# A two-layer decoder on one core: when TensorE runs filler products, how an expert layer's tiles leave, where query spills and zero rows stand

**Trace summary.** How to read it: one execution, slowest core, us unless ns; L and a number is a source line. 1 busy time by engine, 2 the same in 40 slices (tenths; PEclk the granted TensorE clock), 3 DMA queues, 4 the chain that set the end, 5 groups by cost and what they waited for, 6 DMA issues and landing times.

```text
span 1512.0 us, 46849 instructions
## 1 busy us (share of the span) xinstructions
PE 1250.1 (83%) x19471; PEld 796.5 (53%) x19471; DVE 991.6 (66%) x2513; ACT 730.2 (48%) x1814; POOL 236.7 (16%) x216
## 2 busy tenths in 40 slices
PE   4888888696479899898994889888988898889755
PEld 3443434285246666666663346634763476357544
DVE  4576676522558777777773678687858785778533
ACT  1323141442156666666661429543944394439334
POOL 2011121123030103131002030004000400030035
PEclk8989998898779999999996999999998999899878
DMA  9700000011440010110003200000000000000031
GB/s 323 286 8 9 17 1 8 9 55 46 157 159 4 11 39 5 26 24 11 11 5 80 53 1 2 4 1 15 3 4 1 14 3 2 1 15 3 4 101 49
DMA packets 56628, 59.27 MB, mean 39 GB/s; under 512 B 27854, under 2 KB 42065, under 8 KB 55265
## 3 DMA queue, kind: packets, MB, share of 16 engines
q1 hardware_dynamic: 51872, 47.82, 10.0%
q0 software_dynamic: 2528, 5.27, 1.1%
q10 hardware_dynamic: 2016, 3.18, 0.6%
HBM read 32.56 MB, written 24.14 MB: 38 GB/s over the span
## 4 chain that ended last, share of the span: by engine, by line
PE 54%; DVE 18%; ACT 11%; issue 8%; SPq 3%; DMA 3%; POOL 2%; ACTq 0%; POOLq 0%; DVEq 0%
PE ps L1159 5%; PE ps L271 5%; PE ps L1169 5%; DVE arena L620 4%; PE ps L1577 4%; PE ps L1185 4%; PE ps L492 3%; DVE arena L1730 3%; ACT arena L1668 3%; PE ps L1209 3%; PE ps L518 3%; DVE arena L1740 2%; PE ps L1632 2%; ACT arena L1678 2%; ACT arena L1279 2%
## 5 line engine op out<-in xcount | busy, mean ns | idle before, releaser
L1321 DVE TENSOR_REDUCE nmax<-ps 128x1 f32<-128x512 f32 x256 | 166.5, 682 | 70.4 <-PE ps L1169 70.4
L1668 ACT ACTIVATE arena<-ps,arena 128x512 f32<-128x512 f32 (+3 forms) x256 | 134.7, 539 | 74.4 <-DVE arena L1730 71.4
L1279 ACT ACTIVATE arena<-ps,nmax 128x512 f32<-128x512 f32 x172 | 118.9, 695 | 70.6 <-DVE nmax L1321 69.8
L1730 DVE TENSOR_REDUCE arena<-ps 128x1 f32<-128x512 f32 (+3 forms) x256 | 115.6, 484 | 15.1 <-PE ps L1592 13.5
L620 DVE TENSOR_REDUCE arena<-ps 128x8 f32<-128x1232 f32 x64 | 88.9, 1437 | 30.6 <-PE ps L480 30.6
L1329 DVE COPY arena<-ps 128x512 f32<-128x512 f32 x128 | 87.2, 682 | 22.5 <-PE ps L1185 22.3
L1740 DVE TENSOR_SCALAR arena<-arena 128x512 f32<-128x512 f32 (+3 forms) x256 | 92.0, 391 | 5.7
L1678 ACT COPY arena<-ps 128x512 f32<-128x512 f32 x160 | 85.9, 597 | 12.5 <-PE ps L1607 12.5
L271 PE MATMUL ps<-identb 128*128 128x512 bf16 x336 | 90.3, 428 | 1.4 <-DVE kcol L754 1.4
L1587 PE MATMUL ps<-arena 64*128 64x384 f32 (+3 forms) x512 | 88.3, 456 | 0.0
L1623 PE MATMUL ps<-arena 128*64 128x128 f32 x1280 | 87.8, 279 | 0.0
(11 more groups left out here) (354 smaller groups left out, 2574.5 us busy)
## 6 DMA issues: line engine op xcount, KB each, us to landing
xs_d<-onehot SPq DMA_DIRECT2D x4, 2560.0 KB, 26.4
cw<-in_cw SPq DMA_DIRECT2D x2, 2048.0 KB, 11.6
rv<-in_rv SPq DMA_DIRECT2D x2, 1536.0 KB, 16.5
late<-in_gw SPq DMA_DIRECT2D x3, 1024.0 KB, 10.6
arena<-gs_d SPq DMA_DIRECT2D x23, 129.0 KB, 2.1
onehot<-q_s SPq DMA_DIRECT2D x96, 8.0 KB
arena<-xs_d SPq DMA_DIRECT2D x23, 64.0 KB, 1.8
xs_d<-arena SPq DMA_DIRECT2D x23, 64.0 KB, 1.6
```

The source lines that it names most:

```text
L1279: nc.scalar.activation(PB[k % 6], ps[:, k % 5, :], ACT.Exp, bias=nmax[:, u:u + 1], accum_out=rsum[:, b % 2, u:u + 1]).then_inc(SD["exp"], 1)
L1321: nc.vector.tensor_reduce(nmax[:, k % NU:k % NU + 1], ps[:, k % 5, :], AX.X, ALU.max, negate=True)\
L1668: ins = nc.scalar.activation(TF["p%d" % (n % 2)][:, h * S + c0:h * S + c1], ps[:, FSB[n % 2][h], c0:c1], ACT.Exp, bias=TF["nmax"][:, k8:k8 ...
L1730: ins = nc.vector.tensor_reduce(TF["nmax"][:, k8:k8 + 1], ps[:, FSB[n % 2][h], c0:c1], AX.X, ALU.max, negate=True)
```

**Timings so far.**

- time, median of 3: 1510.87 us (1509.27 to 1512.24)
- the profiled execution's own time: 1513.77 us
- its span: 1512.0 us
- granted clock of TensorE, mean: 0.93
- busy: TensorE / VectorE / ScalarE / GpSimd: 1250.1 / 991.6 / 730.2 / 236.7 us
- filler products (L271): 336, 90.3 us, 5% of the chain that ended last
- experts of C: first tile's transposition starts: 304.07 us
- experts of G: total count (L1928) starts: 1434.37 us

**Computes.**

```python
# 4 sequences x 512 tokens x 128 features; two decoder layers, pre-norm
A: x += attn(norm(x))            # layer 0, 16 heads
B: x += cross_attn(norm(x), ctx) # 154 context rows per sequence
C: x += top1_moe(norm(x))        # 8 experts, 128 -> 512 -> 128, gelu
D: x += rel_attn(norm(x))        # layer 1, relative keys and values
E: x += cross_attn(norm(x), ctx)
F: x += rms_block: q,k with rotary, 16 query and 4 key heads of 64, causal
G: top2_moe with a capacity      # 8 experts, 128 -> 256 -> 128
   # y_all[m] of the chosen expert, slot = y or xf, weighted by the router's scores
```

**Modification.**

- Filler products: none before the norms of A; elsewhere 4 or 8, then a wait for the norm's variances, then 3 more. New runs of them stand ahead of the masks (6), the experts of C (8), the attention of D (13, paced by the building of its inputs), and the experts of G (10).
- Expert layer C: each row carries its token's number. GpSimd scatters each result tile straight into a table in token order (`y_d`), and four plain loads bring it back. The copies of the weights move from GpSimd to VectorE. SyncE then issues loads only, and a row buffer is released by the result (`yb`) and no more by its transposition.
- D0: the query spill alternates between two buffers, and the small reads of sequence `b-1` are issued in the turn of `b`, half by SyncE and half by ScalarE.
- Counts in both layers run in bf16 (the operands are 0, 1 or small whole numbers).
- G: the zero rows behind each expert's region are written during the last F, five blocks of 128 rows for each expert in place of one after the last count. TensorE waits there for their start rows.
- Expert numbers are read into registers after or ahead of the products that they stood before.

```diff
             ph, g = DH[k]
             return ph, b * per[ph] + g
 
-        FILL = dict(A=(8, 0), B=(14, 0), C=(14, 0), D=(14, 0), E=(14, 6), F=(24, 0), G=(14, 1))
+        FILL = dict(A=(0, 0, 0), B=(8, 0, 3), C=(8, 0, 3), D=(4, 0, 3), E=(8, 6, 3), F=(8, 0, 3), G=(8, 1, 3))
+
+        def pe_warm(n, bank):
+            for _ in range(n):
+                nc.tensor.matmul(ps[:, bank, :].rearrange("p (a n) -> p a n", a=NT), identb[:, :],
+                                 identb[:, :].unsqueeze(1).to_broadcast([P, NT, P]), start=True, stop=True)
 
         def pe_transpose(pe, b, k, src=xn):
             ph, at = turn(k, b)
             s = SH[ph]
 
-            for _ in range(0 if k == "G" and b + 1 < B else 4 if k == "D" and b else FILL[k][0]):
-                nc.tensor.matmul(ps[:, FILL[k][1], :].rearrange("p (a n) -> p a n", a=NT), identb[:, :],
-                                 identb[:, :].unsqueeze(1).to_broadcast([P, NT, P]), start=True, stop=True)
+            n, bank, more = FILL[k]
+            if not (k == "A" or k == "G" and b + 1 < B or k == "B" and b == 0):
+                pe_warm(n, bank)
+                pe.wait_ge(s["var"], turn(k, b, NNORM)[1] + 1)
+                pe_warm(more, bank)
 
             for i in range(NT):
                 pe.wait_ge(s["xn"], at * NT + i + 1)
...
         used[0] = 0
         NC1 = HID1 // P
-        XB = [cut(P) for _ in range(NXB)]
+        XB = [cut(CW) for _ in range(NXB)]
         TC = dict(**{f"xT{z}": cut(P) for z in range(2)}, **{n + str(z): cut(HID1) for n in "hw" for z in range(2)},
                   **{f"y{z}": cut(P) for z in range(4)})
...
-        xs_d = nc.dram_tensor("xs_d", (XROWS, P), F32, kind="Internal").ap()
+        xs_d = nc.dram_tensor("xs_d", (XROWS, CW), F32, kind="Internal").ap()
+        y_d = nc.dram_tensor("y_d", (B * S, P), F32, kind="Internal").ap()
+        cidx = sb("c_idx", [P, 4], mybir.dt.int32)
         mine = lambda a, b: a[:, b * NT:(b + 1) * NT]
...
             if b:
                 pe.wait_ge(SC["slot"], b)
             rank = ps[:, 7, 0:NT * E1]
-            nc.tensor.matmul(rank, c["tri"], mine(oh4, b).rearrange("p i e -> p (i e)"), start=True, stop=False, skip_group_check=True)
+            nc.tensor.matmul(rank, trib, mine(oh4, b).rearrange("p i e -> p (i e)"), start=True, stop=False, skip_group_check=True)
             if b:
...
+            nc.tensor.matmul(ps[:, 0, 0:E1], onesb, carry[:, :], start=True, stop=True).then_inc(SC["count"], 1)
             pe.wait_ge(SC["table"], 1)
...
-            e = hidden(0)
+            hidden(0)
+            e = expert(0)
             for s in range(NS):
                 if s + 2 < NS:
                     flip(s + 2)
-                following = hidden(s + 1) if s + 1 < NS else None
+                if s + 1 < NS:
+                    hidden(s + 1)
                 result(s, e)
-                e = following
+                if s + 1 < NS:
+                    e = expert(s + 1)
 
         def act_C(act):
             nc.scalar.activation(warm[:, 18:19], c["ones"][:, 0:1], ACT.Gelu)
...
+            def weights(s):
+                e = V.value_load(expert4[0:1, s:s + 1], min_val=0, max_val=E1 - 1)
+                if s >= 2:
+                    dve.wait_ge(SC["h"], s - 1)
+                V.tensor_copy(TC[f"w{s % 2}"], cw1[:, bass.ds(e, 1), :].rearrange("p o n -> p (o n)")).then_inc(SC["w1"], 1)
+                return e
+
+            experts = [weights(0), weights(1)]
             copy(0)
             copy(1)
             for s in range(NS):
-                e = V.value_load(expert4[0:1, s:s + 1], min_val=0, max_val=E1 - 1)
+                e = experts.pop(0)
                 if s + 2 < NS:
                     copy(s + 2)
+                    experts.append(weights(s + 2))
                 dve.wait_ge(SC["y"], s + 1)
                 if s >= 4:
                     dve.wait_ge(SC_st[s % 4], 16 * (s // 4))
+                V.tensor_scalar(cidx[:, s % 4:s % 4 + 1], XB[s % NXB][:, P:P + 1], 2.0 * B * S, None, ALU.add)
                 V.tensor_tensor(TC[f"y{s % 4}"], ps[:, 4 + s % 2, 0:P], b2all[:, bass.ds(e, 1), :].rearrange("p o n -> p (o n)"),
                                 ALU.add).then_inc(SC["yb"], 1)
 
         def dve_C_add(dve, ch, b):
 
-            dve.wait_ge(SC_yg[b], 16 * NT)
+            dve.wait_ge(SC_yg[b], 16)
             for z in range(2):
                 t = slice(b * NT + 2 * z, b * NT + 2 * z + 2)
...
             def load(s):
                 r = sp.value_load(rows4[0:1, s:s + 1], min_val=0, max_val=XROWS - P)
                 if s >= NXB:
-                    sp.wait_ge(SC["tx"], s - NXB + 1)
+                    sp.wait_ge(SC["yb"], s - NXB + 1)
                 sp.dma_start(XB[s % NXB], xs_d[bass.ds(r, P), :]).then_inc(SC_ld[s % NXB], 16)
 
-            for s in range(NXB):
+            for s in range(NS):
                 load(s)
+            for z in range(4):
+                sp.wait_ge(SC_st[z], 16 * len(range(z, NS, 4)))
+            for b in range(B):
+                sp.dma_start(YG[:, b * NT:(b + 1) * NT, :], y_d.rearrange("(t p) d -> p t d", p=P)[:, b * NT:(b + 1) * NT, :])\
+                    .then_inc(SC_yg[b], 16)
+
+        def pool_C(pool):
             for s in range(NS):
-                r = sp.value_load(rows4[0:1, s:s + 1], min_val=0, max_val=XROWS - P)
-                sp.wait_ge(SC["yb"], s + 1)
-                sp.dma_start(xs_d[bass.ds(r, P), :], TC[f"y{s % 4}"]).then_inc(SC_st[s % 4], 16)
-                if s + NXB < NS:
-                    load(s + NXB)
-
-        def pool_C(pool):
-            pool.wait_ge(SC["table"], 1)
-            for s in range(NS):
-                e = nc.gpsimd.value_load(expert4[0:1, s:s + 1], min_val=0, max_val=E1 - 1)
-                if s >= 2:
-                    pool.wait_ge(SC["h"], s - 1)
-                nc.gpsimd.tensor_copy(TC[f"w{s % 2}"], cw1[:, bass.ds(e, 1), :].rearrange("p o n -> p (o n)")).then_inc(SC["w1"], 1)
-            for z in range(4):
-                pool.wait_ge(SC_st[z], 16 * len(range(z, NS, 4)))
-            for n in range(NTT):
-                nc.gpsimd.indirect_dma_start(YG[:, n, :], None, xs_d, bass.IndirectOffsetOnAxis(ap=slot4[:, n:n + 1], axis=0))\
-                    .then_inc(SC_yg[n // NT], 16)
+                pool.wait_ge(SC["yb"], s + 1)
+                nc.gpsimd.indirect_dma_start(y_d, bass.IndirectOffsetOnAxis(ap=cidx[:, s % 4:s % 4 + 1], axis=0),
+                                             TC[f"y{s % 4}"], None, bounds_check=B * S - 1, oob_is_err=False)\
+                    .then_inc(SC_st[s % 4], 16)
 
 
         SDq = [sem("s_d_ldq%d" % i) for i in range(2)]
-        SD = {n: sem("s_d_" + n) for n in ("qsp", "kst", "ldk", "ldv", "kp", "kt", "qt", "v", "spill", "ld", "a", "rk", "rv", "sc", "max", "exp", "t", "pta",
+        SDs = [sem("s_d_qsp%d" % i) for i in range(2)]
+        SD = {n: sem("s_d_" + n) for n in ("kst", "ldk", "ldv", "kp", "kt", "qt", "v", "spill", "ld", "a", "rk", "rv", "sc", "max", "exp", "t", "pta",
                                            "ptv", "pv", "oex", "sum", "rin", "ee", "r", "yn", "y2", "yst", "ao", "at")}
         used[0] = 0
...
         TD0 = dict(kt=TX["kt4"], v=TX["v4"])
+        QT = (aoT[:, :], q_t[:, :])
         q_s, k_s, v_s, x_s, y1_s, y2_s = (nc.dram_tensor(n, (B, P, S), F32, kind="Internal").ap()
...
             nc.scalar.dma_start(one_s(k_s, b), TD0["kt"]).then_inc(SD["kst"], 16)
+            if b:
+                q_landed(act, b - 1)
+                sp_D_other(nc.scalar, 0, b - 1, (1,))
 
         def act_D0_spill(act, b):
...
             dve.wait_ge(SD["kp"], b * 3 + 1)
-            if b:
-                dve.wait_ge(SD["qsp"], b * 16)
+            if b >= 2:
+                dve.wait_ge(SDs[b % 2], 16 * (b // 2))
             for z in range(2):
-                nc.vector.tensor_scalar(q_t[:, z * S // 2:(z + 1) * S // 2].rearrange("p (i r w) -> p i r w", i=DK, r=2),
+                nc.vector.tensor_scalar(QT[b % 2][:, z * S // 2:(z + 1) * S // 2].rearrange("p (i r w) -> p i r w", i=DK, r=2),
                                         by_unit(ps[:, k0, :], z), colb[:, qb:qb + 1], SOFT, ALU.add, ALU.mult)\
                     .then_inc(SD["qt"], 1)
             dve.wait_ge(SD["kp"], b * 3 + 3)
                                     ps[:, k0 + 2, :].rearrange("p (i n) -> p i n", i=NT),
                                     row["D_bv"].unsqueeze(1).to_broadcast([P, NT, P]), ALU.add).then_inc(SD["v"], 1)
 
+        def q_landed(eng, b):
+            eng.wait_ge(SDs[b % 2], 16 * (b // 2 + 1))
+
         def sp_D0(sp, b):
             sp.wait_ge(SD["qt"], b * 2 + 2)
-            sp.dma_start(one_s(q_s, b), q_t[:, :]).then_inc(SD["qsp"], 16)
-            sp.wait_ge(SD["qsp"], 16 * b + 16)
-            sp_D_other(sp, 0, b, (0, 1) if b + 1 < B else (0,))
+            sp.dma_start(one_s(q_s, b), QT[b % 2]).then_inc(SDs[b % 2], 16)
+            if b:
+                q_landed(sp, b - 1)
```

(99 more changed lines are left out.)

18 lines of the change are left out of this document (8 added, 10 removed).

**After the run.** New time over old: 0.9834, so faster.

The changed kernel takes 1485.73 us against 1510.55 us, a ratio of 0.9834 (95% interval 0.9813 to 0.9854). It is 25 us faster, about half of what was forecast. Its profiled execution has a span of 1484.8 us against 1512.0. One slow execution of the kernel with the counts and zero rows as before, 1744.52 us at a mean clock of 0.635 where its five others took 1493.25 to 1500.35, is left out of its ratio and of its median (1497.77; with it 1498.55).

The account below looks back on a forecast made before the run. The prediction took the chain to run through TensorE's fillers, SyncE's transfer issue and short serial steps at the expert layers; 10 + 5 + 5 + 8 + 7 + 6 + 4 + 4 + 3 + 2 - 2 = 52 us gave 1459 us, range 1444 to 1478.

Parts of the forecast that it names:

- Fillers: Fillers outlasting norms: 10 us ahead of F, 5 at A, 5 for B, C and E with D and G.
- Warm starts: Warm starts of C and D give 4 us; a warm first tile of G gives 2 us.
- the norm of F: Ahead of F, 24 fillers take 6.75 us against a 3.4 us norm; 2.5 us each on the path, 10 for four sequences.
- At A, the first attention: Ahead of A's norms, eight fillers of 1.8 us go three times, 5 us.
- The rival, half clock at the norms: At about 24 norms the clock falls, 3.5 us of products at half rate each: 84 us lost, 1545 us; slower 0.03.
- The pace of the first expert layer: Experts of C: 14 results at 2.5 us each from SyncE's load and store; with loads alone TensorE's pace holds, 8 us.
- Gathers and spills: Behind C's experts: scatter and one load in place of gathers, 7 us less; overlapping query spills give 6.
- Into the last expert layer: Before G's tiles: early zero rows 4 us, last four scatters and flight becoming the limit; bf16 counts 3 us.
- TensorE's new wait in the last F: In the last F, TensorE's wait for the start rows costs 2 us.

**Why the forecast had the direction right and twice the size.**

The main cause of the 25 us: transfers at the two expert layers that had been issued and landed one after another were taken off the path, while the moved fillers gave nothing that could be measured. Counts in bf16 and early zero rows shortened the way into the last expert layer from 30.0 to 21.6 us; with these two put back it was 30.4 us and the time 1497.77 us, 7.5 us more by the ratios, with separate intervals. Scattered result tiles and overlapped query spills together shortened the stretch from the first tile of the first expert layer to the second layer's attention from 110.0 to 95.2 us; with both put back it was 107.5 us. In the whole time that pair shows less clearly, as 3.8 us by the ratios with overlapping intervals.

In these stretches the trace gained 23.3 us, and some 21 of them were lost again with the parts put back. In whole times it is 11 us of 25. No kernel had all these parts put back at once, and the start alone differs by 6.5 us between kernels with the same code there, so where the rest of the whole time's gain lies is not shown.

The forecast was 52 us. The 27 us too much are mainly two terms that came to nothing, 20 us for the fillers and 6 for warm starts.

- **Fillers, forecast 20 us: wrong, and the step that failed.** Half of it stood at the norm of F, the last attention block: 24 fillers of 6.75 us over a norm of 3.4 us, 2.5 us of each on the path. With every filler as before, in number and place, the kernel took 1485.08 us (ratio 0.9815, 0.9764 to 0.9866), against 1485.73 (0.9834): a gain of 20 us lies far outside, a few microseconds either way would not show. Three errors stand in the step at F.

  The norm's length was taken from another stage (3.4 us from the last projection to the first transposition); F's takes 4.4 us. The 6.75 us are those of fillers that ran partly at 1.2 GHz: in three sequences they and the transposes ended 7.2 to 7.3 us after the projection, where the changed kernel's end after 5.7. That left 1.5 us, not 2.5. In the first sequence they ran at 2.4 GHz and ended after 5.6, so there was nothing to gain.

  And the shorter run of fillers leaves TensorE idle for 1.4 us inside the norm; in three of four sequences the clock was at its lower level behind it, and the key products took 6.2 us in place of 3.7, 2.5 us more. 1.5 less and 2.5 more is the 1 us by which this stretch grew. With the pause filled by seven more fillers the clock stayed at 1.00 and the stretch fell from 14.4 to 12.2 us, 12.7 in one sequence. The pause alone does not bring the fall: with the first expert layer as before and F unchanged, the key products took 3.7 us in three of four sequences.

  At A, the first attention, the forecast had 5 us for eight fillers dropped three times. There the ways from the first expert layer's transposes to A's became 2.9 us shorter in three sequences together, and A itself, up to the transposes behind it, 3.6 us longer. Up to the first expert layer the trace gained 4.7 us in all, less than the 6.5 us by which kernels with the same code there differ. The fourteen fillers ahead of E, the second layer's cross attention, take 3.2 us, not 4.2 to 4.6.
- **The rival, half clock at the norms:** right in kind, and it should have been a term of the sum. Its price at full size, 84 us, was far off (and 1459 and 84 make 1543, not 1545). TensorE spent 233.3 us at the lower clock in the changed kernel's trace and 214.6 us before; but with all fillers as before it was 219.0, and kernels with the changed fillers had 194.4 to 238.6, so these totals do not separate the two placements.
- **Warm starts of the first expert layer, of attention and of the last one, forecast 6 us: nothing.** Without the added fillers the first expert layer's tiles took 49.9 us, the attention 417.7 and the last layer's tiles 62.1, against 50.4, 421.3 and 62.0 with them.
- **The pace of the first expert layer, forecast 8 us:** 6.2 us were measured. The forecast counted 14 results at 2.5 us each; there were 15 in 35.4 us, 2.4 each, and at TensorE's pace that is a gain of 5.7 us. The mechanism, SyncE's load and store for each tile, is shown in part. With plain stores and GpSimd's copies of the weights put back the tiles took 52.3 and, in a second kernel, 52.8 us, and not the 56.6 of before; so some 2 us come from that part. Most of the rest is one tile: before, one result came 5.42 us behind the last, its load 3.88 us in flight, where the longest such distance with the stores back was 3.10. Whether the change prevents such a late load, or it was chance, is not settled; nor is what the later register reads of the expert numbers gave, which no run put back.
- **Gathers and spills, forecast 7 and 6 us:** 8.6 together, as the two were added though they overlap. The last sequence's transposes start 29.5 us after the last result before and 29.2 after, because ScalarE's reads hold up their copies (1.18 to 0.6 us for each of four). The gain stands behind them: from those transposes to the attention's first product it was 23.9 us before and 15.6 after. Moving the reads to SyncE freed ScalarE and made SyncE the last (47.1 us from the last result to the attention, against 44.8).
- **Into the last expert layer, forecast 4 us for the zero rows and 3 for bf16 counts:** right, 8.5 measured. The last slot numbers, behind the counts, come 3.0 us earlier after the norm's transposes (11.8 us in place of 14.8, and 14.8 again with the counts in fp32), and from them to the first tile it is 5.5 us less. The limit that was named, four scatters and their flight, is the one that the trace shows. TensorE's new wait in the last F, for the start rows, cost 0.5 us (99.8 us from F's last norm to G's, against 99.2 with the zero rows as before), not 2.

The bf16 counts, by form; before, and after:

```profile
L1836 PE MATMUL ps<-g_oh,sqc 128*128 128x64 f32 x2 | 0.7, 448 | 2.9 <-DVE g_oh L684 2.9
```

```profile
L1878 PE MATMUL ps<-g_oh,count 128*128 128x64 bf16 x1 | 0.2, 236 | 2.9 <-DVE g_oh L697 2.9
```

One fp32 count product is two records of 448 ns; one in bf16 is a single record of 236 ns. The Trainium skill, in "FP8 and Floating Point Precision", section "TensorE Precision Notes", has true fp32 take four passes through the array. The trace agrees that fp32 costs more than bf16 here; it shows two records and not the passes in them.

**What to carry to other kernels.**

Filler products that end a little after a norm are not waste to their full length: what counts is their end against the norm's own end at that stage, and what the clock does behind a pause. When a change shortens them, price the next products at both clock levels before a gain is booked. Two changes to neighbouring steps of one serial chain should be summed only after asking which queue, here ScalarE's, each leaves as the last one.

**What the runs showed of the hardware that was not expected.**

- Code that is the same ran for different times by the clock alone. In the changed kernel and two of the others (ten fillers behind the variances of F's norm; all small query reads on SyncE) every instruction up to the first expert layer is the same. Its first tile came at 298.3, 295.9 and 302.4 us. The windows up to C's last norm in the latter two, with TensorE's busy time after the length and the granted clock third from the end:

```profile
0.00:280.90 280.90, 229.28 (x1691) 109.66 (x1691) 180.05 (x486) 82.32 (x136) 44.46 (x39) 0.90 0.25 88
```

```profile
0.00:287.10 287.10, 235.94 (x1690) 114.81 (x1690) 180.02 (x486) 82.14 (x136) 44.99 (x39) 0.88 0.25 87
```

  TensorE is busy 6.7 us longer with as many products, VectorE as long as before. So single effects under 5 us can hardly be read from one total here, but from the stretch in which they act.
- Where the clock did not fall behind the pause in F's norm, it mostly fell later in the same F. With fillers up to F's transposes the stretch there ran at 1.00, and in two of three later sequences 6.8 us at 1.2 GHz followed some 27 us on, in a part of F whose code was not changed. Just before the first of these falls (1175.9 us) TensorE had waited for VectorE twice, 1.86 and 0.70 us. The changed kernel has the same two waits at 1180.4 and 1182.7 us and kept 2.4 GHz there. With the last expert layer's counts and zero rows as before the norm's pause of 1.4 us passed at 1.00 in the second sequence, and the fall came behind these waits (1032.2 us). So neither pause decides alone, and what does stays open.
- The Trainium skill, in "TensorE: Matmul & The Clock Gate", section "What's actually happening", says that the number of slow products at a kernel's start varies from run to run. The traces here agree in kind, in the middle of a kernel: from the transposes of A to those of B in the third sequence, the same instructions took 18.1 us in one kernel (ten fillers at F) and 20.0 us in another (all reads on SyncE).
